# Transposed scores of a first attention round: its last six pairs, two pairs to a step, in seven PSUM banks

## The diff under test

In the first round, pairs 26 to 31 are issued in steps 32, 34 and 36, two in each; steps 33, 35 and 37 have none. Their twelve items go round seven banks: the three of `low` and the four halves of the two `sbank` tiles. The first use of a half of `sbank` waits until VectorE has reduced the plain scores in it; the eighth item and later ones wait for the exponential seven items before. The hidden layer waits in addition for all exponentials before it writes `sbank`. The second round is as before.

```diff
@@ -48,6 +48,8 @@
 TH = T // 2
 ITEMS = 2 * PAIRS
 ST_BANKS = 3
+TAIL = ITEMS - 12
+TAIL_BANKS = 7
 LAG = 6
 PV_STEPS = (10, 11)
 TURN_STEP = 4
@@ -221,6 +223,11 @@
         out_bank = [stb[0], stb[1], pv[:, :], wide[0]]
         score_bank = [pv[:, :], misc, stb[0], stb[1]]
         half_bank = [misc, pv[:, :]]
+        tail_bank = [low[:, 1, :], low[:, 2, :], low[:, 0, :]] + wide
+
+        def st_bank(r, item):
+
+            return tail_bank[(item - TAIL) % TAIL_BANKS] if r == 0 and item >= TAIL else low[:, item % ST_BANKS, :]
         proj_bank = [stb[0], stb[1]]
 
         x_tiles = t["x"].rearrange("(t p) d -> p t d", p=P)
@@ -288,6 +295,13 @@
         SIDES = {"A": {VALUES_IN: [("project_v", "A")], BIAS_IN: [("setup", "A")], ROUND_END + 3: [("context_turn", ("A", 0))]},
                  "B": sparse_sides()}
         LAST = {k: max(max(TURN_AT), max(SIDES[k])) + 1 for k in "AB"}
+
+        def transposed(r, step):
+
+            n = step - LAG
+            if r == 0 and n >= TAIL // 2:
+                return (n, n + 1) if n % 2 == 0 and n < PAIRS else ()
+            return (n,) if 0 <= n < PAIRS else ()
 
         def unit_of(u):
 
@@ -554,13 +568,18 @@
                         pe.wait_ge(sem("sp_exp"), T)
                 for c in range(2):
                     item = 2 * n + c
+                    late = item - TAIL
                     if item == 2:
                         take("misc", ("exp_done", ITEMS * (r + 1)))
+                    elif r == 0 and late >= TAIL_BANKS:
+                        pe.wait_ge(sem("exp_done"), item - TAIL_BANKS + 1)
+                    elif r == 0 and late >= ST_BANKS:
+                        pe.wait_ge(sem("max_done"), PAIRS - 1 if late < ST_BANKS + 2 else PAIRS)
                     elif item >= ST_BANKS:
                         pe.wait_ge(sem("exp_done"), ITEMS * r + item - ST_BANKS + 1)
                     lines = slice((first + c) * VW, (first + c + 1) * VW)
                     for kt in (2 * a, 2 * a + 1):
-                        last = pe.matmul(low[:, item % ST_BANKS, kt % 2 * HALF:(kt % 2 + 1) * HALF],
+                        last = pe.matmul(st_bank(r, item)[:, kt % 2 * HALF:(kt % 2 + 1) * HALF],
                                          kx[K_OF[g]][lines, kt * P:(kt + 1) * P], qp[u % 2][lines, :],
                                          start=True, stop=True)
                     last.then_inc(sem("st_done"), 1)
@@ -604,8 +623,8 @@
                 elif r and step > PAIRS + 1:
                     pe.wait_ge(sem("max_done"), 2 * PAIRS)
                     keep_warm(wide[0], WARM["end"])
-                if 0 <= step - LAG < PAIRS:
-                    st_pair(r, step - LAG)
+                for n in transposed(r, step):
+                    st_pair(r, n)
                 if step in TURN_AT:
                     turns(r, TURN_AT[step])
                 if step in VALUES_AT:
@@ -704,6 +723,7 @@
                         pe.wait_ge(sem("x1_ready"), T)
                     if k == "F2":
                         pe.wait_ge(sem("act_L1"), 2 * FT)
+                    pe.wait_ge(sem("exp_done"), ITEMS * (1 if k == "F1" else 2))
                     for h in range(parts):
                         pe.wait_ge(sem("own_turned" if k == "F2" else f"xnT_{k}"), h + 1)
                         tokens = xn_ownT[:, :] if k == "F2" else xnT[k][:, tokens_of(h)]
@@ -753,7 +773,7 @@
                     act.wait_ge(sem("pv_done"), 2 * (UNITS * r + u - 2) + a + 1)
                 act.wait_ge(sem("st_done"), ITEMS * r + n + 1)
                 act.activation(pT[u % 2][:, j, 2 * a:2 * a + 2, :],
-                               low[:, n % ST_BANKS, :].rearrange("p (k q) -> p k q", q=HALF), ACT.Exp, scale=SCALE
+                               st_bank(r, n).rearrange("p (k q) -> p k q", q=HALF), ACT.Exp, scale=SCALE
                                ).then_inc(sem("exp_done"), 1)
 
             def sparse_exp(h):
@@ -764,9 +784,9 @@
                                    accum_out=sall[:, i:i + 1]).then_inc(sem("sp_exp"), 1)
 
             def core(r, step):
-                if 0 <= step - LAG < PAIRS:
-                    exp_item(r, 2 * (step - LAG))
-                    exp_item(r, 2 * (step - LAG) + 1)
+                for n in transposed(r, step):
+                    exp_item(r, 2 * n)
+                    exp_item(r, 2 * n + 1)
                 if step == ROUND_END:
                     load_table(ACT.Gelu_apprx_tanh)
                 u, a = VALUES_AT.get(step, (0, 0))
```

## The computation

```
x = x + attn_a(layernorm(x))   # 16 heads of width 8, circulant projections
x = x + ffn(layernorm(x))      # mixture of depths: top half of the tokens by router score, gelu
x = x + attn_b(layernorm(x))   # 16 dense heads and a sparse top-k attention, then a relu layer
x = x + ffn(layernorm(x))
# in each attention, for every head:
logits = einsum('bqhd,bkhd->bhqk', Q, K) * scale
weights = softmax(logits)
out = einsum('bhqk,bkhd->bqhd', weights, V)
```

## The kernel as it stood

| what | value |
|---|---|
| median of 3 runs | 249.58 us (248.1 to 265.81) |
| the profiled execution's own time | 249.42 us |
| its span on the slowest core | 247.6 us |
| PE busy | 233.1 us (94%) |
| DVE busy | 181.7 us (73%) |
| ACT busy | 148.3 us (60%) |
| chain that ended last, PE low L563 | 15% of the span |
| chain that ended last, PE pv L597 | 11% |
| mean granted TensorE clock, core by core | 0.958 to 0.993 |

### Profiler output for the unedited kernel

One profiled execution on the slowest core, in us unless ns is written; L12 is line 12 of the kernel. 1 busy time (PEld: TensorE's weight loads), 2 busy tenths in 40 slices (PEclk: granted clock), 3 DMA queues, 4 the chain that ended last, 5 costly groups with the idle time before them and its releaser, 6 DMA issues.

```text
span 247.6 us, 4829 instructions; the slowest of 8 cores (243.0 to 247.6 us)
## 1 busy us (share of the span) xinstructions
PE 233.1 (94%) x1797; PEld 139.6 (56%) x1797; DVE 181.7 (73%) x391; ACT 148.3 (60%) x334; POOL 81.4 (33%) x224
## 2 busy tenths in 40 slices
PE   7899999999999899999989999999999987989975
PEld 2427667666765459633555545455556443959554
DVE  6389687667752169487798889899998999582855
ACT  2313666566656417184899999999999461406012
POOL 5200006000000040400666666666666567020330
PEclk9999999999999799999999999999999999799979
DMA  6910000000000000000000000000000000000000
GB/s 110 266 60 0 3 3 1 3 0 4 0 3 0 0 3 0 0 3 0 3 0 4 0 3 0 0 3 1 4 0 3 1 0 3 0 0 3 0 0 21
DMA packets 1654, 3.13 MB, mean 13 GB/s; under 512 B 352, under 2 KB 1248, under 8 KB 1632
## 3 DMA queue, kind: packets, MB, share of 16 engines
q1 hardware_dynamic: 1632, 2.83, 4.7%
HBM read 2.70 MB, written 0.13 MB: 11 GB/s over the span
## 4 chain that ended last, share of the span: by engine, by line
PE 67%; DVE 14%; ACT 7%; issue 4%; POOL 3%; DMA 3%; SPq 0%; DVEq 0%; ACTq 0%
PE low L563 15%; PE sbank L539 14%; PE pv L597 11%; PE sbank L498 6%; ACT junk L807 4%; PE sbank L711 4%; DMA w_first<-in_first 3%; ACT pT L755 2%; PE low L724 2%; PE pv L580 2%; DVE W L936 2%; PE low L639 1%; DVE top L938 1%; PE sbank L673 1%; PE pv L583 1%
## 5 line engine op out<-in xcount | busy, mean ns | idle before, releaser
L912 DVE TENSOR_REDUCE mpad<-sbank 128x2 f32<-128x1024 f32 x64 | 77.6, 1221 | 22.7 <-PE sbank L539 22.2
L755 ACT ACTIVATE pT<-low 128x512 f32<-128x512 f32 x128 | 69.6, 593 | 35.6 <-PE low L563 34.9
L563 PE MATMUL low<-qp,kx 32*128 32x256 f32 x512 | 87.9, 400 | 1.6 <-ACT pT L755 1.6
L539 PE MATMUL sbank<-kx,qm 32*128 32x512 f32 x256 | 72.3, 634 | 0.0
L563 PEld LDWEIGHTS low<-qp,kx 32*128 32x128 f32 x512 | 58.5, 184 | 11.4 <-ACT pT L755 5.1
L807 ACT ACTIVATE junk<-E,cand 128x512 bf16<-128x512 f32 x62 | 44.6, 724 | 1.8 <-POOL cand L411 1.2
L498 PE MATMUL sbank<-warm 128*128 128x512 bf16 x154 | 43.5, 400 | 1.4 <-POOL warm L382 1.4
L597 PE MATMUL pv<-pT,vp 128*32 128x256 f32 x512 | 35.6, 399 | 1.6 <-DVE ctxt L889 1.6
L539 PEld LDWEIGHTS sbank<-kx,qm 32*128 32x128 f32 x256 | 21.0, 183 | 21.0 <-issue 18.1
L498 PEld LDWEIGHTS sbank<-warm 128*128 128x128 bf16 x154 | 13.2, 102 | 23.8 <-issue 14.3
L597 PEld LDWEIGHTS pv<-pT,vp 128*32 128x32 f32 x512 | 14.0, 112 | 18.3 <-issue 10.4
(11 more groups left out here) (202 smaller groups left out, 275.2 us busy)
## 6 DMA issues: line engine op xcount, KB each, us to landing
w_B<-in_B SPq DMA_DIRECT2D x1, 896.0 KB, 10.6
row_pack<-in_rows SPq DMA_DIRECT2D x1, 704.0 KB, 7.8
w_A<-in_A SPq DMA_DIRECT2D x1, 576.0 KB, 9.0
x<-in_x SPq DMA_DIRECT2D x2, 128.0 KB, 3.3
w_first<-in_first SPq DMA_DIRECT2D x1, 206.0 KB, 6.4
out<-x_out SPq DMA_DIRECT2D x2, 64.0 KB, 1.6
colp<-in_colp SPq DMA_DIRECT2D x1, 0.5 KB, 10.6
own_at<-in_own_at SPq DMA_DIRECT2D x1, 1.0 KB, 10.2
```

The costliest lines, as they stand in the source:

```text
L539: last = pe.matmul(sbank[n % 2][:, c, :], qm[g][lines, tokens], kx[K_OF[g]][lines, :], start=True, stop=True)
L563: last = pe.matmul(low[:, item % ST_BANKS, kt % 2 * HALF:(kt % 2 + 1) * HALF], kx[K_OF[g]][lines, kt * P:(kt + 1) * P], qp[u % 2][lines, : ...
L755: act.activation(pT[u % 2][:, j, 2 * a:2 * a + 2, :], low[:, n % ST_BANKS, :].rearrange("p (k q) -> p k q", q=HALF), ACT.Exp, scale=SCALE) ...
L912: dve.tensor_reduce(lines[:, p % 2 * 2:p % 2 * 2 + 2, ONES_AT[g]], sbank[step % 2][:, :, :], AX.X, ALU.max, negate=True).then_inc(sem("max ...
```

## Measured

The kernel now needs 0.85% less time.

The changed kernel took 246.5 us (median of 4 runs, 246.31 to 246.68), where the kernel before, now with one more run, took 248.99 us. The ratio is 0.9915, 95% interval 0.9895 to 0.9934: about 2.1 us less. Medians are given over all runs of a kernel, ratios and intervals over its fast runs alone: one of the four runs of the kernel before was slow (265.81 us), and its three fast ones took 248.10, 248.39 and 249.58 us. The profiled execution took 246.68 us, with a span of 244.8 us on its slowest core.

A forecast was written before the change was run, and what follows sets the result against it. TensorE was taken to set the pace from step 32, its time going by the most loaded row group. 2.8 (passes and hand-overs) + 0.7 (clock) - 0.2 (ScalarE) = 3.3 us gained, giving 246.3 us, range 244.3 to 248.5.

The forecast's parts named there:

- net sum of the passes and hand-overs: End of first round, from step 32: 3.9 us removed by fewer TensorE passes, about 0.8 and 0.3 us back, net 2.8 us.
- The hand-over of the turns' bank: Top of the stretch: without pair 27 between the turns, the second waits for VectorE to empty the bank, about 0.8 us.
- The cost on ScalarE: End of first round: exponentials closer to the end, table load in the way of the last context copy, 0.2 us off.
- the clock: Last values of the first round: fewer hold-ups may keep 2.4 GHz, worth up to 1.3 us, counted as 0.7.
- The feared side: Held-up turns bring half clock early, over double pairs, values and projection: 251.5 us; slower by over 2% given 0.04.

## Afterwards

### Why the prediction was right, and which term of it was wrong

The forecast was 246.3 us, no gain over 2%; measured were 246.5 us and a ratio of 0.9915 (0.9895 to 0.9934). That the two times lie 0.2 us apart is in part luck. The forecast took 3.3 us off 249.58 us, the median of three runs of the kernel before; with a fourth run it was 248.99 us, and in two later series of 13 runs each 248.18 and 248.71 us. The gain itself was forecast as 3.3 us and measured as about 2.1 us.

- The main cause of the 2.1 us gained is that neighbouring pairs of transposed scores (a pair is two items of 128x512), which lie in different row groups of TensorE (groups of 32 of its rows), now pass through it together. Two pairs take 1.09 us at the end of the round where they had taken 2.93 us. With both pairs put on the same two row groups (so that half of them hold scores of other heads), all else as in the changed kernel, they took 2.03 us, the stretch to the first write of x lost 2.1 of its 2.7 us, and the kernel was slower than before (251.19 us, ratio 1.0107). The Trainium skill (TensorEngine Tiling (Array Packing), Key Properties) states that different tiles of the array can execute weight loads and matmuls in parallel. These runs agree, with 1.09 us against 2.03.
- The passes need banks (of PSUM, one to an item) as well. With two pairs to a step in three banks the fourth item waited for an exponential and ran alone, 2.92 us for two pairs, and the kernel took 255.09 us (ratio 1.0277). With the seven banks alone, at one pair to a step, 1.7 of the 2.7 us came, since the last two pairs stand together in any case. So most of the gain needed only the banks, and the new order of the pairs added 1.0 us in the stretch.
- The net sum of the passes and hand-overs was predicted as 2.8 us, less 0.2 for ScalarE, in all 2.6. Measured on a core at full clock in both kernels: 2.7 us, 16.1 to 13.4. This too is closer than its parts: the passes and hand-overs gave 3.1 us, and 0.5 us was lost behind them, so two misses of 0.3 us cancel. The hand-over of the turns' bank was taken as 0.8 us and left 0.98 us idle, so the pair that used to stand there had been nearly free: with the first two pairs left in steps of their own (32 and 33) and two pairs only in steps 34 and 36 the stretch was 0.2 us shorter than in the changed kernel.
- The cost on ScalarE was named but sized too small: 0.3 us of waiting for exponentials in the last values and 0.2 us in the contexts, whose last copy stood behind the table load, 0.5 us against 0.2. The Trainium skill (TensorEngine Tiling (Array Packing), PSUM Bottleneck) states that after a fourfold speedup of TensorE the copy out of PSUM may become the bottleneck. With about twofold passes the trace shows a beginning of it at the tail of this round: the weight loads of the last values waited 0.59 us for an exponential, which ScalarE reads from PSUM.
- The wrong term is the clock. The prediction counted 0.7 us for values that would run at 2.4 GHz instead of 1.2. In place they did more than that: seven cores had taken 17.4 to 17.7 us and now took 13.4, so that 1.3 us and more of their gain was clock. At the end of the kernel no such gain shows. When warming matmuls removed the same half clock from the kernel before, so that all eight cores kept 2.4 GHz in the stretch, the kernel took 248.29 us against 248.71 (ratio 0.9991, 0.997 to 1.0011): no change is shown, 1.3 us is excluded, and 0.7 us lies at the edge of the interval. In the profiled execution of the changed kernel the slowest core had a half-clock stretch of 13.6 us at the end of the second round where it had had one of 6.8 us, and its part of the way there took 3.2 us longer (28.4 for 25.3 us); 1.6 us of that came back behind it, where an old half-clock stretch of 3.4 us was gone. Without the 0.7 us the sum is 2.6 us; the ratio gives 2.1.
- Why the half clock lengthened there in some cores and not in others (four of the eight in the same execution had 13.6 us in that place, the other four 6.8 us or less; before the change one had 13.6 us) was not tried, and stays open. So do the last few tenths on the core at full clock in both: it was 2.6 us ahead at the first write of x and 2.0 us at the end.
- The feared side, half clock brought on by the held-up turns over the double passes, with 251.5 us, did not come: no core of the changed kernel fell to 1.2 GHz in the stretch. Half clock did come where the passes were spoilt: with both pairs on the same row groups seven cores took 17.1 to 21.7 us for 15.5 at full clock, with three banks 19.5 to 23.7 for 18.2.

### What to carry to other kernels

Count small-contraction matmuls by the most loaded row group, not by their number: put work of different row groups next to each other, give every item that is to pass together its own bank, and check that the engine that empties the banks keeps up. Leave an item where it fills the hand-over of a shared bank; doubling that step gained nothing. And price a half-clock stretch that a change removes at zero for the whole kernel until a run shows that the slowest of the cores keeps the gain.

### What the runs showed that was not expected

- TensorE fell to 1.2 GHz on seven cores at the end of the first round of the kernel before, where its two idle times, as core 0 shows them, were 0.52 and 0.62 us; the eighth had 0.52 and 0.63 us and did not fall. In the changed kernel an idle time of 0.98 us a little earlier was followed by no fall on any core. With both pairs of a step on the same two row groups, the same 0.98 us was followed by a fall on seven cores within 2.5 us of its end. So the length of the wait does not decide alone; what TensorE does around it counts as well, and which part of that was not tried. Four warming matmuls, 1.2 us of work within those idle times, kept it at 2.4 GHz on all eight cores.
- Removing a half-clock stretch of 3.4 us from seven of eight cores, worth 1.3 us and more to each of them by the first write of x, left the time of the whole kernel unchanged within its interval (ratio 0.9991, 0.997 to 1.0011).
- The loss from spoilt passes was larger through the clock than by itself: with two pairs to a step in three banks a core at full clock took 18.2 us for the stretch, 2.1 us more than before, and the other seven took 19.5 to 23.7 us; the kernel lost 6.9 us (ratio 1.0277).
